# Transposing normed rows by DMA instead of on TensorE, in a macaron block on one core

**Trace summary.** How to read it: one execution, slowest core, us unless ns; L and a number is a source line. 1 busy time by engine, 2 the same in 40 slices (tenths; PEclk the granted TensorE clock), 3 DMA queues, 4 the chain that set the end, 5 groups by cost and what they waited for, 6 DMA issues and landing times.

```text
span 1597.4 us, 21707 instructions
## 1 busy us (share of the span) xinstructions
PE 1531.7 (96%) x7574; PEld 769.8 (48%) x7574; DVE 996.1 (62%) x1392; ACT 557.2 (35%) x1080; POOL 502.4 (31%) x422
## 2 busy tenths in 40 slices
PE   4999989999899889989999999999999999999999
PEld 3555445555444444435544554455444444555444
DVE  3676744444438887897879887988923633444334
ACT  2555224444222333334333443333333113444311
POOL 0321121221234554152434443343512122222153
PEclk9999999999999999999999999999999999999999
DMA  6786543334481664165413641364236143333495
GB/s 251 286 328 255 199 136 103 119 118 114 160 256 66 231 191 132 36 169 158 133 43 120 183 145 36 100 188 142 71 108 218 53 143 121 119 117 116 133 312 194
DMA packets 117465, 243.76 MB, mean 153 GB/s; under 512 B 15985, under 2 KB 40562, under 8 KB 113906
## 3 DMA queue, kind: packets, MB, share of 16 engines
q1 hardware_dynamic: 79632, 138.97, 25.7%
q10 hardware_dynamic: 26370, 66.17, 13.3%
q0 software_dynamic: 11360, 37.23, 8.0%
HBM read 168.39 MB, written 72.88 MB: 151 GB/s over the span
## 4 chain that ended last, share of the span: by engine, by line
PE 83%; DVE 7%; DMA 4%; issue 3%; POOL 2%; ACT 1%; SPq 0%; POOLq 0%; DVEq 0%; ACTq 0%
PE bank L1255 36%; PE bank L1269 17%; PE bank L1374 13%; PE bank L1399 6%; PE bank L983 2%; PE bank L1357 2%; PE bank L1095 2%; PE bank L408 2%; DMA rows<-sorted_y,slots 1%; PE bank L1387 1%; DVE region L1003 1%; PE bank L388 1%; DMA xnd<-rows 1%; DMA region<-xnd,idxs 1%; DVE stats L417 1%
## 5 line engine op out<-in xcount | busy, mean ns | idle before, releaser
L1255 PE MATMUL bank<-xT,wb 128*128 128x512 bf16 x2688 | 622.6, 383 | 15.9 <-DVE sgh L1636 11.4
L1255 PEld LDWEIGHTS bank<-xT,wb 128*128 128x128 bf16 x2688 | 264.9, 99 | 331.7 <-issue 25.5
L1589 POOL TENSOR_TENSOR hs<-sgh,hs 128x512 bf16<-128x512 f32 x126 | 154.5, 1226 | 708.1 <-ACT hs L1491 708.1
L1269 PE MATMUL bank<-wb,hs 128*128 128x512 bf16 x1536 | 365.7, 382 | 0.5 <-POOL hs L1589 0.5
L1269 PEld LDWEIGHTS bank<-wb,hs 128*128 128x128 bf16 x1536 | 151.2, 100 | 177.6 <-issue 10.6
L1374 PE MATMUL bank<-wr,region 128*128 x936 | 230.8, 384 | 0.0
L1636 DVE TENSOR_TENSOR sgh<-bank,sgh 128x512 f32<-128x512 f32 x128 | 88.1, 689 | 217.9 <-PE bank L1255 216.6
L1491 ACT ACTIVATE hs<-sgh 128x512 bf16<-128x512 f32 x128 | 80.9, 632 | 340.9 <-DVE sgh L1636 336.4
L1003 DVE TENSOR_TENSOR region<-region 128x1024 f32<-128x1024 f32 x128 | 182.3, 1424 | 2.5
L1582 POOL DMA_INDIRECT region<-xnd,idxs x78 | 74.0, 949 | 256.1 <-PE bank L1357 254.5
L1481 ACT ACTIVATE sgh<-bank 128x512 f32<-128x512 f32 x128 | 76.4, 597 | 199.7 <-PE bank L1255 198.1
(11 more groups left out here) (162 smaller groups left out, 1598.0 us busy)
## 6 DMA issues: line engine op xcount, KB each, us to landing
wb<-wsplit ACTq DMA_DIRECT2D x42, 1024.0 KB, 6.1
wb<-wsplit ACTq DMA_DIRECT2D x42, 512.0 KB, 4.0
sorted_y<-region SPq DMA_DIRECT2D x78, 256.0 KB, 2.0
wsplit<-wb SPq DMA_DIRECT2D x8, 1536.0 KB, 6.4
wr<-wall SPq DMA_DIRECT2D x6, 1536.0 KB, 8.5
rows<-x SPq DMA_DIRECT2D x32, 256.0 KB, 4.9
region<-wall SPq DMA_DIRECT2D x8, 1024.0 KB, 8.8
xnd<-rows SPq DMA_DIRECT2D x32, 256.0 KB, 2.9
```

Of the source, the lines that this page charges most:

```text
L1255: m = e.matmul(ps[:], wb[:, w % 2, wp, at:at + P], xt[:, xp, c, :], start=(i == 0), stop=(i == 3 * NDC - 1))
L1269: m = e.matmul(psD[tt][:], hs[:, s % 2, hp, tt * P:(tt + 1) * P], wb[:, w % 2, wp, at:at + D], start=(first and i == 0), stop=(last and i ...
L1589: e.tensor_tensor(hs[:, s % 2, 1, :], sgh[:, s % 2, :], hs[:, s % 2, 0, :], ALU.subtract).then_inc(S("h_lo").sem, 1)
```

**Timings so far.**

| | before |
|---|---|
| median of 3 runs | 1597.19 us (1595.26 to 1597.26) |
| the profiled execution, its own time | 1599.15 us |
| its span, first to last instruction | 1597.4 us |
| granted TensorE clock, mean | 0.986 |
| PE busy | 1531.7 us, 96% |
| DVE, ACT, POOL busy | 996.1, 557.2, 502.4 us |
| DMA moved | 243.76 MB, mean 153 GB/s |

**Computes.**

```python
x = x + 0.5 * _L0_ffn_ref(_layernorm(x, axis=-1), w12, w3, router_w, expert_bias, sw1, sw2, sw3)
x = x + _L0_attn_ref(_layernorm(x, axis=-1), ...)
x = x + 0.5 * _L0_ffn_ref(_layernorm(x, axis=-1), w12, w3, router_w, expert_bias, sw1, sw2, sw3)
```

```python
shared_out = silu(x @ sw1.T) * (x @ sw2.T) @ sw3.T
scores = sigmoid(x @ router_w.T)
_, top_idx = top_k(scores + expert_bias, 2)        # weights: the two scores over their sum
h1, h2 = split(einsum('td,ehd->teh', x, w12), 2)
routed_out = sum over e of combine[t, e] * ((silu(h1) * h2) @ w3[e].T)
```

**Change tried.** The high and low parts are now made from the normed rows themselves, in row order, and the DMA engines transpose them. For a tile, ACT writes the high part (`act_high`) and DVE the low part (`vec_low`) next to each other into one buffer `parts` of 128 rows x 1024 bf16. SP issues a transposing DMA of 128 x 1024 bf16 into `xT` (or into `region`, where two images' `xT` lie) and then stores the same buffer to `xnd` (`sp_cross`). `xnd` is now 2048 rows of 1024 bf16, as many bytes as before. TensorE's f32 transposes of a tile and the f32 copy `xT32` stay, for the logits alone; ACT's bf16 copy goes.

In the routed stages the gathered rows come already split. SP transposes them by DMA straight into one of three `xsT` buffers; the four TensorE transposes, the ACT copy and the DVE subtraction of each block go. POOL's gather of block k + 3 waits for the transposing DMA of block k.

Around this, six x tiles are loaded at the start instead of four, and a tile is normalised in place. ACT issues the raw weight loads 0 and 1 once the first x tile has landed; SP issued them before. The transposes and logits of tiles 0 to 3 move from before slot 0 into slots 0 and 1. The tiles of the second feed-forward move by up to a slot, and half of them use other row buffers. The diff, cut to its core:

```diff
-    xnd = nc.dram_tensor("xnd", [ROWS, D], F32).ap()
+    xnd = nc.dram_tensor("xnd", [ROWS, 2 * D], BF16).ap()
...
-                self.xr = T(4 + self.q) if self.f else T(n % 4)
-                self.xc = T(6 + self.q)
+                self.low_rows = self.f and self.tt >= 2
+                base = 0 if self.low_rows else 4
+                self.xr = T(base + self.q) if self.f else T((0, 1, 2, 3, 6, 7)[n % 6])
+                self.xc = T(base + 2 + self.q) if self.f else self.xr
+                self.parts = T(base + self.q).bitcast(BF16)
                 self.xT32 = T(8)
...
+            def parts_free(self, e):
+                last = self.n - (4 if self.j >= 4 else 2)
+                if self.low_rows and self.j < 4:
+                    evacuated(e, 3)
+                elif last >= 0:
+                    kept(e, last)
+                    crossed(e, last)
+
...
+            def sp_cross(self, e):
+                e.wait_ge(S("p_lo").sem, self.n + 1)
+                if self.f and self.tt == 0 and self.i < IMAGES - 1:
+                    e.wait_ge(S("h_u").sem, UNIT * (self.i + 2 + 1))
+                e.dma_start(self.to.rearrange("p a c r -> p (a c) r")[:, :, self.cols], self.parts,
+                            transpose=True).then_inc(S(f"p_xt{self.tt}").sem, 16)
...
-                n = self.n
-                if not self.f and n >= 2:
-                    e.wait_ge(S("side_made").sem, piece("rows", n - 2))
-                    e.wait_ge(S(f"p_kept{self.q}").sem, kept(n - 2))
-                e.wait_ge(S("p_rstd").sem, n + 1)
+                e.wait_ge(S("p_rstd").sem, self.n + 1)
                 e.tensor_scalar(self.xc, self.xr, mv[:, self.q, 0:1], rstd[:, self.q, :], ALU.subtract,
...
+            def act_high(self, e):
+                e.wait_ge(S("p_xc").sem, self.n + 1)
+                self.parts_free(e)
+                if self.f:
+                    e.wait_ge(S(f"p_x2st{self.tt}").sem, 16 * (self.j // 4 + 1))
+                e.activation(self.parts[:, 0:D], self.xc, ACT.Copy).then_inc(S("p_hi").sem, 1)
+
+            def vec_low(self, e):
+                e.wait_ge(S("p_hi").sem, self.n + 1)
+                e.tensor_tensor(self.parts[:, D:2 * D], self.xc, self.parts[:, 0:D], ALU.subtract).then_inc(S("p_lo").sem, 1)
 
...
-                if self.n:
-                    e.wait_ge(S("p_lo").sem, self.n)
-                if self.f and self.tt == 0 and self.i < IMAGES - 1:
-                    e.wait_ge(S("h_u").sem, UNIT * (self.i + 2 + 1))
-                e.activation(self.xT32, ps[:], ACT.Copy)
-                e.activation(self.to[:, 0, :, self.cols], ps[:].rearrange("p (c r) -> p c r", c=NDC),
-                             ACT.Copy).then_inc(S("side_read").sem, 1)
-
-            def vec_low(self, e):
-                e.wait_ge(S("side_read").sem, piece("rows", self.n))
-                e.tensor_tensor(self.to[:, 1, :, self.cols], self.xT32.rearrange("p (c r) -> p c r", c=NDC),
-                                self.to[:, 0, :, self.cols], ALU.subtract).then_inc(S("p_lo").sem, 1)
+                e.activation(self.xT32, ps[:], ACT.Copy).then_inc(S("side_read").sem, 1)
...
         for n in range(NT):
             at = n - 7 if n < 4 else n - 4
-            loaded = None if n < 4 else TILE[n - 4][NORMED] + 1
-            TILE.append((loaded, at, at + 1, (at + 2, 0), (at + 2, 3 if n < 4 else 4)))
+            rows_at, logits_at = ((n // 2, 3 * (n % 2)), (n // 2, 3 * (n % 2) + 2)) if n < 4 else ((at + 2, 0), (at + 2, 4))
+            TILE.append((n - 5 if n >= 6 else None, at, at + 1, at + 2, rows_at, logits_at))
         for i in range(IMAGES):
             ready = OUT_AT[2 * i + 1][1][0] + 1
             if i < IMAGES - 1:
-                for k, at in enumerate((ready + 1, ready + 2, ready + 4, ready + 5)):
-                    TILE.append((at - 1 if k else ready, at, at + 1, (at + 2, 0), (at + 2, 4)))
+                for at in (ready + 1, ready + 2, ready + 3, ready + 4):
+                    TILE.append((at - 1, at, at + 1, at + 2, (at + 2, 0), (at + 2, 4)))
...
-        xs = [take(D) for _ in range(RX)]
-        xsT = [take(D, BF16).rearrange("p (a n) -> p a n", a=2) for _ in range(2)]
+        xs = [take(D, BF16) for _ in range(RX)]
+        xsT = [take(D, BF16) for _ in range(RX)]
...
                     Prep(n).sp_load(e)
-                load_raw(e, 0)
-                load_raw(e, 1)
-                load_raw(e, NU)
...
+                    for p in preps(s, HIGH):
+                        p.sp_cross(e)
+                    if s == -1:
+                        load_raw(e, NU)
...
+                    def rows_T(k):
+                        e.wait_ge(S(f"rows_gathered{k % RX}").sem, gathered(f, k))
+                        if k >= RX:
+                            e.wait_ge(S("r_h").sem, NB * f + k - RX + 1)
+                        e.dma_start(xsT[k % RX].rearrange("p (c n) -> p c n", c=2 * NDC), xs[k % RX],
+                                    transpose=True).then_inc(S(f"r_T{k % RX}").sem, 16)
+
+                    def store(k):
+                        e.wait_ge(S("r_yo").sem, NB * f + k + 1)
+                        e.dma_start(sorted_y[k * P:(k + 1) * P, :], yo[k % 2]).then_inc(S(f"y_stored{k % 2}").sem, 16)
+
+                    for k in range(RX):
+                        rows_T(k)
                     Evac(8 if f else 1).sp_store(e)
                     for k in range(NB):
-                        e.wait_ge(S("r_yo").sem, NB * f + k + 1)
-                        e.dma_start(sorted_y[k * P:(k + 1) * P, :], yo[k % 2]).then_inc(S(f"y_stored{k % 2}").sem, 16)
+                        if k + RX < NB:
+                            rows_T(k + RX)
+                        if k:
+                            store(k - 1)
...
-                    def rows_T(k):
-                        q = k % RX
-                        e.wait_ge(S(f"rows_gathered{q}").sem, gathered(f, k))
-                        if k >= 1:
-                            e.wait_ge(S("r_lo").sem, NB * f + k)
-                        for c in range(NDC):
-                            m = e.transpose(psX[:, c * P:(c + 1) * P], xs[q][:, c * P:(c + 1) * P], ident[:])
-                        m.then_inc(S("r_T").sem, 1)
...
-                        e.wait_ge(S("r_lo").sem, NB * f + k + 1)
+                        e.wait_ge(S(f"r_T{k % RX}").sem, gathered(f, k))
...
+                e.wait_ge(S("x_loaded0").sem, 16)
+                load_raw(e, 0)
+                load_raw(e, 1)
...
+                    for p in preps(s, HIGH):
+                        p.act_high(e)
...
-                        e.wait_ge(S("r_T").sem, NB * f + k - RX + 1)
+                        e.wait_ge(S(f"r_T{k % RX}").sem, gathered(f, k - RX))
...
+                    if s >= 0:
+                        for p in preps(s, HIGH):
+                            p.vec_low(e)
```

103 lines of the change are left out of this document (48 added, 55 removed).

**After the run.** Change in run time: -1.2%.

| | before | after |
|---|---|---|
| median | 1597.22 us (1595.26 to 1598.83, 4 runs) | 1578.38 us (1575.04 to 1580.27, 4 runs) |
| the profiled execution, its own time | 1599.15 us | 1575.04 us |
| its span | 1597.4 us | 1573.3 us |
| granted TensorE clock, mean | 0.986 | 0.988 |

The ratio of the medians is 0.988, interval 0.986 to 0.9901: the change saves 18.8 us. The forecast was 1555, a saving of 42. The two profiled executions lie 24.1 us apart, because the one of after is its fastest and the one of before its slowest; single executions of a kernel scatter by some 5 us.

What follows compares the result with a forecast made beforehand. TensorE, busy 96% of the span, was taken as the bound. Gains of 34.3 + 2.1 + 6.7 = 43.1 us from 1599.15 gave 1556.0 (median 1554), forecast 1555; own bounds 1545 to 1575, stated range 1545 to 1591.

Steps and rivals of the forecast that it cites:

- Part 1: Routed blocks: four f32 transposes, 0.44 us, leave TensorE's path in each of 78 blocks, 34.3 us; a block takes 4.11 us.
- Part 3: Starts of both routed stages: first matmul up waits for gather 0 and one transposing DMA, gaining 1.5 + 0.6 = 2.1 us.
- the third rival: Routed blocks: table read or hidden chain leaves TensorE idle for the 0.44 us saved; 1590, or 1588 median; chance 0.05.
- Part 2: Transposing DMA's price in routed blocks: 1.0 us of moving, 3.0 us to landing, plain issue 0.33 us; hidden behind matmuls.
- The first two rivals: Transposing DMAs: pieces in turn, about 1984 us, chance 0.08; small pieces taking 4.6 us of the engines, 1757 us, chance 0.09.
- the two pages named in the prediction: Skill pages on transposing DMA: 1309 ns per 128x128 tile, estimated 10.5 us a block; or 261 GB/s, estimated 1.0 us.
- Part 4: Program start: first shared matmul at 20.5, 11.7 us earlier, less 5.0 us for four tiles in slots 0 and 1; net 6.7.
- Part 5: Unit 0, tile preparation and attention: DMA share 0.84 covered, ACT one copy for another; counted 0, within 4 us.
- its upper terms: Forecast's slow bound, 1575: start 0, stage starts -10, attention -4, a gain of 20 us.

Runs made afterwards that it cites:

- Section 4 of the experiments: Changed kernel with extra transposing DMAs per block of the second routed stage: one more 1597.44 us, two more 1635.36 us, mixed small and large ones 1605.24 us.
- the last experiment: Changed kernel plus extra second-stage transposing DMAs: two of 128 x 256 for blocks 0 to 20, one of 128 x 1024 for blocks 21 to 38; 1605.24 us.

**Why the prediction was right or wrong.**

**Part 1, the routed blocks, was right in the block, and counted four sets too many.** A block takes 4.11 us in both stages, to the digit. But two of a stage's 39 sets of transposes stand ahead of its first matmul up, and Part 3 counts their going once more: 4 x 0.44 = 1.8 us stand in both parts. From first to last hidden copy the stages gained 2 x 15.5 = 31.1 us. Neither the hidden transposes nor the table read became late, so the third rival fell; TensorE waits for L1726 in the whole run only 2.2 us.

**Part 2, the transposing DMA, was sized too low but stayed hidden.** The transposes of the routed stages in after (SP's hold in ns; who waited for them, us and times), and a stretch of the first stage as a row:

```profile
L1255 SPq DMA_TRANSPOSE region<-region x78: 1232/1238/2298, 230.2 to 1459.6; - x78
  POOL region L1608: 219.1, 68
  PE bank L1407: 10.2, 2
DMA to landing us min/median/max: 3.0/4.1/5.8
```

```profile
234.45:394.50 160.05, 158.61 (x828) 76.58 (x846) 48.39 (x114) 52.81 (x114) 34.01 (x36) 0.99 0.83 188
```

It lands in 3.0 us at best and 4.1 at the median, where I took 3.0. It holds SP 1.24 us, where I took a plain issue's 0.33. The DMA share rose from 0.35 to 0.83: 0.83 x 4.11 = 3.4 us a block against 1.6, so 1.8 us by this count, not 1.0. The page shows 132145 packets under 512 B now, 15985 before, which may be why; no run separates size from number. None of it reached the path: 1.24 + 0.33 of SP and 3.4 of the engines are under 4.11, and the loop over three buffers is 4.1 + 3.4 + 1.2 = 8.7 of 12.3 us. TensorE waits for a transpose twice in 78 blocks, at the two stage starts. The first two rivals fell. Section 4 of the experiments shows how near their point of decision lies: one more transpose per block in the second stage alone, and the gain of the whole change is gone in the total (0.9998), in part through that edit's own wait.

On the two pages named in the prediction: a transposing DMA of 256 KB was in flight for 4.1 us and a block of 4.11 us left room for it, so the Trainium skill's 1309 ns for a 128x128 tile ("VectorE: DVE Perf Modes", the three transpose paths) can't be added up over a block's eight tiles. The 261 GB/s of the Trainium skill ("DMA: Bandwidth & Descriptors", latency and other measured facts) would give an estimated 1.0 us of moving; by the busy share it is 1.8 here, which, as section 4 shows, counts more than blocks are slowed by.

**Part 3, the stage starts: 2.1 us forecast, about 1.3 found.** The chain at both starts:

```profile
230.15 4.17 DMA region<-region
234.45 3.69 PE bank L1407 x10
...
1307.58 3.65 DMA region<-region
1311.36 4.98 PE bank L1407 x12
```

Less what had been gained by then (1.78 and 8.62), the first matmul up is 0.74 and 0.53 us earlier than in the earlier trace rows. The landing was 4.17 and 3.65 us instead of 3.0. In the second stage even this was lost again by the first hidden copy (-8.57 there against -8.62 before the stage): the 12 matmuls up took 4.98 us at a mean granted clock of 0.55 behind 5.0 us in which TensorE did nothing, where before it was 4.2 us at 0.65 behind 2.2 us of that and a set of transposes. In the first stage, where TensorE did nothing for 5.2 us now and 2.9 before, the gain at that copy was 1.75 us.

**Part 4, the start of the program: 6.7 us forecast, 1.8 found.** The chain:

```profile
8.67 1.39 SPq L381
...
10.12 7.36 DMA xnd<-rows
...
17.56 0.64 ACT rows L408
...
24.30 2.72 PE bank L1296 x6
```

The sequence was as forecast; two sizes were not. Tile 0's transpose and store were to land "by about 13"; the store landed at 17.48, because its issue stands behind the transpose's 1.39 us on SP and it then takes 7.36 us among the raw loads. The next transpose held SP for 5.12 us there, not the 0.33 of a plain issue. The late landing moves the first matmul from 20.5 to 24.30. The four tiles in slots 0 and 1 cost 7.9 - 1.8 = 6.1 us instead of 5.0: TensorE waits 0.78 us for ACT's copy at L421 ahead of the second logits, and the first transposes take 0.85 instead of 0.44. The kernel before with its raw loads moved alone was 3.4 us ahead at slot 2, so the 1.8 us that the start gave need no transposing DMA.

**Part 5, the rest, is the step that failed.** It said "ACT one copy for another" and "I count 0, within 4 us". For unit 0 that held: the gain stays at -1.8 from slot 2 to slot 22, with the DMA engines at 0.89 and not 0.84. For the attention it did not. The costs of the copies were right. What I didn't ask was when the new copy is done: the copy that went (L397) ran as soon as TensorE's transposes were ready, and the one that came (L408) stands in ACT's queue behind a copy that waits for DVE, while DVE waits for it. This round trip, at six of the 12 tiles beside the attention, held DVE for 9.6 us and stretched the low parts by 3.0, and with it TensorE lost 11.3 us between slots 50 and 115. Low parts a slot later, and high parts first in the slot, take it away in two ways and win 12.4 and 14.5 us against the changed kernel's median of 1578.38. The old plan and the old tile slots won 3.5 and 1.6 us, and kept the loss in these slots.

**The sum**, by the profiled executions: routed stages with their starts 32.8 (forecast 36.4), start 1.8 (6.7), the rest -10.5 (0): 24.1 against 43.1. The medians lie 5.3 us closer together than the profiled executions, which is their scatter. The measured 1578.38 lies outside the bounds that the forecast gave to its own mechanism, 1545 to 1575 (its upper terms, a gain of 20.3 us, would give 1577). It lies inside the stated range only because that reaches up to 1591, the third rival's time, and the third rival did not happen: the range held by luck.

The fastest version makes the high parts first in the slot and has the pieces of tiles 0 and 1 ahead of slot 0, 1562.73 us: 35 us below before in the medians beside it, 15.7 below the change's median of another chip. Against the high parts first alone (1563.9) the difference is within the scatter.

**What to carry to other kernels.**

When work moves from TensorE to a DMA, cost three things apart: its time to landing, its hold on the issuing queue, and its share of the 16 engines; here the queue's bound showed first, with three transposes a block, and its holds had lengthened beside them. When one copy replaces another at the same price, ask what stands ahead of it in its queue and who waits for it: a producer placed behind an operation that waits for its own consumer makes a round trip between two engines, which no busy time shows. Put the producer first in the slot, or the consumer in the next one.

**What the runs showed of the hardware.**

- A transposing DMA holds SP for 1.24 us in the changed kernel's routed stages (median of 78), and one of 128 x 256 bf16 for no less than 1.17, 1.25 at the median. The hold grows beside other DMA work: 5.12 us once among the raw loads at the start, a median of 1.86 and once 4.69 beside large extra transposes. A plain store of 256 KB holds it 0.33, and 0.58 to 1.00 where transposes crowd the queue.
- It lands in 3.0 us at best and 4.1 at the median in the routed stages, 2.4 for 128 x 256, up to 9.5 beside raw weight loads at the start, where it moved with the load, up to 9.8 in the kernel with one extra transpose a block, and once 10.9 in the last experiment.
- The busy share of the DMA engines can pass 1 (1.08, 1.10 and 1.15) with less slowdown than it would ask for: at 1.15 most blocks kept 4.11 us.
- A DMA issue on ACT's queue isn't held back by computations ahead of it in the program (issued at 17.41, splits from 17.94).
- A DVE operation beside one of POOL's can take longer: 1.23 us instead of 0.68 for L412 beside L1615, 3.37 instead of 1.22 for L1026 beside L1132. Not beside every one: twice L1026 ran its whole 1.22 us beside POOL's L1093.
